# Four transpositions set between the six matmuls of an attention step

**Profile.** The page is one execution under the profiler, slowest core; times in us unless marked ns, Lnnn a source line. Parts: engine busy times, 40 slices in busy tenths (PEclk is TensorE's granted clock), DMA queues, the critical chain, the costliest instruction groups (busy, mean ns, idle before and its releaser), DMA issues.

```text
span 769.3 us, 16379 instructions
## 1 busy us (share of the span) xinstructions
PE 667.1 (87%) x5478; PEld 565.1 (73%) x5478; DVE 544.2 (71%) x1322; ACT 528.7 (69%) x1070; POOL 432.7 (56%) x442
## 2 busy tenths in 40 slices
PE   1589989888988979999989999877989999889793
PEld 0478878777877868888878888764768888677682
DVE  3456777876778787778777778782596776569495
ACT  2368868767877767888877888754657776647471
POOL 5677757778778597775586766530000003464564
PEclk9999999999999999999999999996899999999897
DMA  7020220221202211001110000027447777678342
GB/s 213 29 97 25 75 98 17 92 80 61 95 23 88 98 36 68 26 27 35 57 61 16 28 12 17 19 78 235 142 141 240 241 242 254 215 242 272 118 131 82
DMA packets 51936, 79.36 MB, mean 103 GB/s; under 512 B 6273, under 2 KB 31854, under 8 KB 51854
## 3 DMA queue, kind: packets, MB, share of 16 engines
q1 hardware_dynamic: 47182, 69.23, 28.1%
q0 software_dynamic: 4096, 8.40, 3.7%
q10 hardware_dynamic: 576, 0.69, 0.3%
HBM read 47.82 MB, written 29.88 MB: 101 GB/s over the span
## 4 chain that ended last, share of the span: by engine, by line
PE 46%; DVE 18%; POOL 18%; issue 9%; ACT 3%; SPq 2%; DMA 1%; ACTq 1%; another core or an unknown queue 1%; DVEq 0%; POOLq 0%
PE bank L1514 5%; PE bank L1738 5%; PE projections L1674 4%; PE bank L1674 4%; POOL heads_parted L752 3%; DVE mx L1113 3%; PE bank L1565 3%; POOL expert_rows L814 3%; POOL QK L832 2%; POOL xn L792 2%; PE bank L1742 2%; PE bank L1551 2%; DVE rot L1098 2%; PE bank L1529 2%; PE bank L1532 2%
## 5 line engine op out<-in xcount | busy, mean ns | idle before, releaser
L876 ACT ACTIVATE QK<-bank 120x512 fp32r<-120x512 f32 x256 | 155.0, 606 | 40.1 <-PE bank L1514 34.8
L870 ACT ACTIVATE prob<-bank 128x384 f32<-128x384 f32 x256 | 128.0, 500 | 61.1 <-PE bank L1554 59.1
L832 POOL DMA_INDIRECT QK<-expert_outs,out_at x64 | 68.4, 1069 | 170.5 <-DMA expert_outs<-prob 140.4
L1514 PE MATMUL bank<-identr,heads_parted 128*120 128x128 f32 x1024 | 138.1, 261 | 28.3 <-POOL heads_parted L752 21.1
L1113 DVE TENSOR_REDUCE mx<-bank 128x3 f32<-128x384 f32 x256 | 140.8, 550 | 28.4 <-PE bank L1532 26.4
L1514 PEld LDWEIGHTS bank<-identr,heads_parted 128*120 128x120 f32 x1024 | 106.8, 141 | 36.6 <-POOL heads_parted L752 25.5
L1416 DVE TENSOR_TENSOR QK<-vaug,QK 128x512 fp32r<-128x512 f32 x124 | 85.3, 694 | 48.7 <-ACT QK L990 31.8
L752 POOL TENSOR_TENSOR heads_parted<-rot,heads_parted 128x640 fp32r<-128x640 f32 x64 | 101.0, 1577 | 33.2 <-ACT heads_parted L901 31.9
L747 POOL TENSOR_TENSOR rot<-rot,t 128x512 f32<-128x512 f32 x64 | 82.1, 1283 | 44.2 <-DVE t L1106 43.9
L1529 PE MATMUL bank<-QK 120*128 120x256 f32 x256 | 94.8, 370 | 5.5 <-DVE mx L1113 5.2
L1551 PE MATMUL bank<-QK 122*128 122x256 f32 x256 | 90.5, 354 | 1.5 <-DMA QK<-mT 1.5
(11 more groups left out here) (225 smaller groups left out, 1606.5 us busy)
## 6 DMA issues: line engine op xcount, KB each, us to landing
wb<-weight_parts SPq DMA_DIRECT2D x46, 512.0 KB
weight_parts<-wb SPq DMA_DIRECT2D x18, 512.0 KB
rot<-expert_rows SPq DMA_DIRECT2D x23, 256.0 KB
expert_outs<-prob SPq DMA_DIRECT2D x23, 256.0 KB
xn<-in_L_ffn_W SPq DMA_DIRECT2D x16, 256.0 KB, 4.6
xn_parts<-wb SPq DMA_DIRECT2D x16, 256.0 KB, 2.5
heads_parted<-xn_parts SPq DMA_DIRECT2D x8, 512.0 KB
expert_rows<-zeros SPq DMA_DIRECT2D x15, 256.0 KB, 2.7
```

Source lines behind the costliest of these rows:

```text
L870: act_f(prob[:, g % 2 * HG + n, :], ST_PS[n % 2][:, 0:3 * P], ACT.Exp, scale=SCALE).then_inc(s_exp, 1)
L876: act_f(stacked(g, i), B_PS[bank_of(k)][0:KQ, :].rearrange("p (h t) -> p h t", h=HG), ACT.Copy)\
L1514: ins = nc.tensor.transpose(B_PS[bank_of(k)][0:KQ, n * P:(n + 1) * P].bitcast(F32R), parted(g)[:, j * PH + 2 * n + odd, :], identr[:, :])
```

**Starting point.**

| | before |
|---|---|
| median of 3 runs | 769.65 us (769.53 to 776.57) |
| profiled execution | 771.1 us, span 769.3 us |
| mean granted clock | 0.958 |
| TensorE matmul busy | 667.1 us, 87% |
| VectorE busy | 544.2 us, 71% |
| ScalarE busy | 528.7 us, 69% |
| GpSimd busy | 432.7 us, 56% |

**Computes.**

```python
xn = _layernorm(x)
kv_c = xn @ W_kv; kv_c = kv_c * rsqrt(mean(kv_c * kv_c) + EPS) * g_kv
q_c = xn @ W_q
q = concat([heads(q_c @ W_qdec), rope(heads(q_c @ W_qrope))])
k = concat([heads(kv_c @ W_kdec), rope(heads(xn @ W_krope))])
scores = einsum('bhqd,bhkd->bhqk', q, k) * scale      # causal
attn = softmax(where(causal, scores, -inf)) @ heads(kv_c @ W_vdec) @ W_o
x = x + attn + moe(xn)
```

**Patch.** The three functions become generators that yield behind each matmul or transposition, and the step draws from them in turn: first score matmul, a transposition, the two other score matmuls, a transposition, first maxima matmul, a transposition, the two other maxima matmuls, a transposition. The order of units in the ring stays. The waits of each function stand ahead of its first instruction, as before.

```diff
                 for n in range(HG):
                     ins = nc.tensor.transpose(B_PS[bank_of(k)][0:KQ, n * P:(n + 1) * P].bitcast(F32R),
                                               parted(g)[:, j * PH + 2 * n + odd, :], identr[:, :])
-                ins.then_inc(s_bfill, 1)
+                    if n == HG - 1:
+                        ins.then_inc(s_bfill, 1)
+                    yield
...
                 g, n = staged(t, s, SC_AT)
-                if g is not None:
-                    head_scores(g, n)
+                scores = head_scores(g, n) if g is not None else iter(())
                 g, n = staged(t, s, MAX_AT)
-                if g is not None:
-                    scores_for_max(g, n)
+                maxima = scores_for_max(g, n) if g is not None else iter(())
                 lag, i = TURN_AT[s]
-                if group(t - lag):
-                    turn_parted(t - lag, i)
+                turned = turn_parted(t - lag, i) if group(t - lag) else iter(())
+                for next_matmul in (scores, turned, scores, scores, turned, maxima, turned, maxima, maxima, turned):
+                    next(next_matmul, None)
+                for rest in (scores, maxima, turned):
+                    next(rest, None)
```

**Outcome.** The edit cost 10.6% of the run time.

The kernel with the change takes 853.54 us (843.98 to 858.76, 10 runs), the kernel before 770.26 us beside it (764.68 to 776.57, 10 runs): ratio 1.1056, interval 1.1007 to 1.1105. That is 83 us more. The profiled execution took 849.48 us, its span 847.8 us, at a mean granted clock of 0.952 (0.958 before).

What follows compares the result with a forecast made beforehand. The prediction took TensorE to set the pace in attention, with new stalls on the ring's bank: 769.65 + 58 + 5 + 8 = 841 us. It forecast 840 us, range 795 to 885.

Steps and rivals of the forecast that it cites:

- TensorE sets the pace in attention, and two steps in four will wait for VectorE to read the maxima of the step before: In attention, TensorE has no idle time between steps; after the change 2 of 4 steps stall in 64 groups.
- Each such wait is 0.60 us, and a quarter of them are covered by output work, 63 us in all: First transposition due 0.32 us after the last maxima matmul's start, bank read at 0.92; 96 stalls, 58 us, plus some 5.
- The wait for GpSimd's low halves now holds up five matmuls, 8 us: In attention, 14 waits hold up five matmuls that used to run ahead of them, 0.6 us each: 8 us.
- The change removes no instruction and only moves two things: In an attention step, the first transposition with its wait comes about 0.6 us earlier; the maxima end about 0.3 us later.
- The way to the other side: Transpositions' weight loads hide behind matmuls, stalls fit idle time: 0.14 us less in 256 steps, 734 us; over 1% faster: 0.10.

**Why the prediction was right, and what it left out.**

The main cause is the ring of three PSUM banks: the change makes the first transposition of a step wait for its bank right behind the first score matmul, while the maxima that filled that bank end later. With a fourth bank, taken from the transposed scores, and everything else as in the change, the cost fell from 83 to 29 us (801.86 against 773.22 us for the old order on four banks), and TensorE's wait for VectorE in 50 to 500 us from 41.3 to 3.9 us.

- *TensorE sets the pace in attention, and two steps in four will wait for VectorE to read the maxima of the step before.* Right, and in the steps named. Number the steps of a beat 0 to 3: steps 0 and 2 lost 0.72 and 0.80 us each ahead of their first transposition, steps 1 only 0.05. From the first score matmul's weight load to that of the next step, steps 0 grew by 44 us in all, steps 2 by 31 and steps 1 by 4, and steps 3 shrank by 2: 77 of the 78 us between the two profiled executions. Moving the waits alone, with every instruction in its old place, cost 50 us.
- *Each such wait is 0.60 us, and a quarter of them are covered by output work, 63 us in all.* The net is near (54 us by the times with a fourth bank, 43 us by attention alone), but that is luck: both parts erred to the low side. The usual stall is 0.68 us, with VectorE idle and prompt: the transposition was due 0.26 us behind the start of the last maxima matmul, not 0.32, and was let go 0.94 us behind it, not 0.92. And output work covers little: in the steps behind it the stall was 0.33 to 0.94 us. That is 91 us of stalls in steps 0 and 2, against 12 us ahead of their first transpositions before. What brings the sum back is other waits that shrink when every step takes longer: outside the transpositions TensorE waited some 12 us in 50 to 500 us before the change and not at all after it, and its wait for GpSimd fell from 18.0 to 11.7 us.
- *The wait for GpSimd's low halves now holds up five matmuls, 8 us.* Right in size: that wait alone, moved ahead, cost 9 us (ratio 1.0133, 1.0081 to 1.0185). The 0.6 us each behind that figure should have been 0.48: without a wait the first transposition's weight load came 0.61 us behind the step's first before, and comes 0.13 us behind it now.
- *The change removes no instruction and only moves two things.* This is the step that failed: the sum has no term for the new order, and it is not free. A transposition costs 0.09 us in a row of four and 0.11 to 0.12 us between matmuls, and a step without a wait went from 0.98 to 1.07 us in the two traces. By the distances of the weight loads that is 0.07 to 0.09 us a step, over 256 steps 18 to 23 us. No run measured this cost by itself. The nearest pair, a ring in which the turned parts take their bank ahead of the maxima, gave 805.21 us with the transpositions in a row and 839.60 us with them interleaved, with different waits in the two; its steps without a wait differ by 0.07 us. The 29 us left on four banks, less 9 us for GpSimd, come near it, but the single bank for the transposed scores lengthens steps there too.
- *The way to the other side: weight loads of the transpositions hide behind matmuls, 0.14 us less a step.* A step became longer, not shorter. A reading of it, which no run tested by itself, is that these loads hide while the loads behind them come out: the next score or maxima matmul has a 128-column load, and before the change three of the four such float32 loads in a step stood behind 256-column matmuls; now all four stand behind a transposition of 128 columns. That reading rests on the distances of the weight loads in the traces. The Trainium skill, TensorE: Matmul & The Clock Gate, section LDWEIGHTS, puts a load's time at its columns divided by 1.2 ns, whatever its rows; by that, as an estimate, 128 columns take 107 ns. The distances in the trace are near that: 0.12 us from the first score matmul's load to the second's before, and 0.10 us from a transposition's load to the one behind it after; the record of one such load is 0.19 us and overlaps the next.

The sum was 841 us, the forecast 840 us, the time 853.54 us. The 12 to 13 us between them are accounted for, as an estimate, by the omitted order, 18 to 23 us, less the bank's wait, priced 9 us too high (63 for the 54 of the times).

**What to carry to other kernels.**

Where instructions on an in-order engine are interleaved, their waits move with the first of them: work out for every wait when it falls due and when what it waits for is done, before counting what the interleaving may hide. In a ring of buffers measure from the last write into a buffer to the next use of it, and hold that against the reader's start and duration; here 0.94 us was needed, the old order gave 1.00 us and the new one 0.3 us. Exchanging the order in the ring handed the wait to another reader here (839.60 us), while one more buffer took most of it away (29 us lost instead of 83).

**What the runs showed of the hardware.**

Four transpositions in a row are cheaper on TensorE than the same four between matmuls: 0.09 us each against 0.11 to 0.12 us, at a granted clock of 1.00 (2.4 GHz) in both stretches (303.14 to 304.12 us before, 335.86 to 336.93 us after). And moving one PSUM bank from the transposed scores to the ring left the time of the old order where it was, 773.22 us, ratio 1.0029 (0.9995 to 1.0063), by a gain and a loss: from first score load to first score load, steps 1 and 3 took 26 us more in all, steps 0 and 2 20 us less, and what follows attention made up the rest.
